# Routing inside the time mixing: scatter of four tiles per turn into a region per expert, tile rows fetched by address

## The chip, the cores and the metric

The kernel runs on one core of a Trainium2 chip. The metric is the time of one execution on the device, in microseconds (us). The engines are named as the profile names them: PE (TensorE, matmul), PEld (its weight loads), DVE (VectorE), ACT (ScalarE), POOL (GpSimd) and SP (SyncE, which here only issues DMAs). PSUM is the memory that PE writes, SBUF the memory that the other engines work in, and a DMA is a transfer that an engine's queue issues.

## The reference, cut to what matters

```python
x = L0_attn_inputs                                   # 16 sequences x 256 tokens x 128
x = _layernorm(x + _L0_attn_ref(x, ...))             # RWKV time mixing and channel mixing
x = _layernorm(x + _L0_ffn_ref(x, ...))              # 8 experts, each token to one of them
x = _layernorm(x + _L1_attn_ref(x, ...))
x = _layernorm(x + _L1_ffn_ref(x, ...))              # soft mixture of experts

def _L0_ffn_ref(x, router_w, router_b, w1, b1, w2, b2):
    logits = jnp.einsum('bsd,de->bse', x, router_w) + router_b
    top1 = jnp.argmax(jax.nn.softmax(logits, axis=-1), axis=-1)
    out = jnp.zeros_like(x)
    for i in range(8):
        h = jnp.einsum('bsd,df->bsf', x, w1[i]) + b1[i]
        a, g = jnp.split(h, 2, axis=-1)
        y = jnp.einsum('bsh,hd->bsd', a * jax.nn.sigmoid(g), w2[i]) + b2[i]
        out = out + jnp.where((top1 == i)[..., None], y, 0.0)
    return out
```

The 4096 tokens are 32 tiles of 128 rows. Only the expert that a token chose has to be computed for it.

## The kernel before, in words

The kernel is a row of blocks. In each block every engine runs its own program, the engines meet only at semaphores, and a block begins when all engines have ended the one before.

1. **Time mixing and channel mixing** (layer 0, `step` of L322, L368, L463, L561 and L696). Two sequences (`u` = 0 and 1, four tiles) make a turn, and there are 8 turns. `pipeline` (L303) runs the steps -2 to 8. Step s works on four parts of four turns at once: N (norm of the input, turn s+2), M (time mixing, turn s+1), C (channel mixing, turn s) and R (router, turn s-1). Three steps are written out at either end and five run in a loop. Each engine has its parts in a fixed order. In DVE's step the exponents come first (L600), then the norm's moments for N, then `weighted_values` (L658): `take_values`, the scan `run_state` (L621), `kept_part`, `both_parts`, `inverse`, first for `u` = 0 and then for `u` = 1, and between them `save_logits` (L654) for R. Then come the second sum of C for `u` = 0 (`gated`, L687 and L691, with its moments), the first sums of M for both `u` (L679) and the second sum for `u` = 1. POOL turns moments into `rstd` and `shift` (`to_rstd`, L549, four small operations for each norm) and adds `x01` (L578). ACT applies the norms (L459).
2. **Routing** (L761). When all 32 tiles have their logits, DVE finds each token's expert for all tiles at once, PE counts by two matmuls (L816, L817), DVE works out for each token a row of `sorted_x` in DRAM (`slot_of`, L804) and for each tile of `sorted_x` its expert (`tile_expert`). The experts' rows stand behind one another, each expert's filled up to a whole tile. POOL then issues 32 indirect DMAs (L828), one for each tile of `xa`, each of which writes 128 rows to the rows that `slot_of` names. `sorted_x`, 40 tiles, was filled with zeros by one DMA in the second step of the time mixing (L342).
3. **Experts** (L885). 39 tiles of `sorted_x` are worked off, two to a step, 20 steps, 18 of them in 9 passes of a loop. SP's step (L895) issues in this order: the two tiles `xg` for the step after next (L900), the two experts' weights `w1` for the step after next (L914; the expert's number is read into a register first, L913), the two results `y_rows` (L909). PE transposes `xg`, multiplies by `w1` (L947) and, one step later, by `w2` (L937). DVE makes `hidden` (L1006) and `y_rows` (L998); each `y_rows` waits until the store of the one before from the same buffer has landed.
4. **Layer 1** (L1162) fetches each tile's expert rows from `sorted_y` by `slot_of` and computes the rest.

Of the kernel before, what the change touches and what calls it, by code (L numbers as in the profile page):

```python
# [73 lines left out]
def two_layer_kernel(nc, x_in, vecs_in, rows_in, consts_in, w, out):  # L74
# [19 lines left out]
    sorted_x = nc.dram_tensor("sorted_x", [XTILES * P, D], F32, kind="Internal").ap()  # L94
# [3 lines left out]
    with ctx:  # L98
# [47 lines left out]
        logits = sb("logits", [P, TILES, E])  # L146
        slot_of = sb("slot_of", [P, TILES], I32)
        tile_expert = sb("tile_expert", [P, XTILES], I32)

# [8 lines left out]
        pool_passed = sem("pool_passed")  # L158
        scattered = sem("rows_scattered")
# [84 lines left out]
        def bufs(name, shape, dt=F32, scope=rw):  # L244
# [41 lines left out]
            turned3 xa_cols_ready logits_ready take_ready xa_saved""".split()}  # L286
        borders_set = sem("borders_set", rwkv_sems)
# [14 lines left out]

        def pipeline(eng, step):  # L303
# [7 lines left out]
            for s in range(-2, 1):  # L311
                step(live(s), *place(s))
            with eng.Fori(0, TURNS - 3) as i:
                step(FULL, i + 3, i + 2, i + 1, i)
# [3 lines left out]
        with nc.Block() as block:  # L318

            @block.sync  # L320
            def _(sp):
                def step(parts, n, m, c, r):  # L322
# [10 lines left out]
                    if "R" in parts:  # L333
                        for u in range(U):
                            sp.wait_ge(R["normed3_ready"][u], r * NT + NT)
                            sp.dma_start(xa[:, bass.ds((r * U + u) * NT, NT), :], normed3[u][:, :, :]
                                         ).then_inc(R["xa_saved"][u], 16)

                    if parts == "NM":

                        sp.wait_ge(zero_made, 1)
                        sp.dma_start(sorted_x.rearrange("(t p) d -> p t d", p=P),  # L342
                                     zeros[:, :].unsqueeze(1).to_broadcast([P, XTILES, D])).then_inc(zeroed_sem, 16)
# [10 lines left out]
                pipeline(sp, step)  # L354

            @block.tensor
            def _(pe):
# [10 lines left out]
                def step(parts, n, m, c, r):  # L368
# [10 lines left out]
                    def receptance(u):  # L379
# [8 lines left out]
                        last.then_inc(R["rc_ready"][u], 1)  # L388

# [51 lines left out]
                    if "N" in parts:  # L441
                        for u in range(U):
# [3 lines left out]
                            turn(bank(u, 1), normed1[u], R["turned1"][u])  # L446
                    if "M" in parts:
# [4 lines left out]
            def _(act):  # L452
                def normalise(k, t, u, src, dst):
                    rstd, shift = norms[k][1:]
                    act.wait_ge(R[f"rstd{k}"][u], t + 1)
                    if k == 3:
                        act.wait_ge(R["xa_saved"][u], t * 16 + 16)
                    for j in range(NT):
# [82 lines left out]
            def _(pool):  # L541
# [6 lines left out]

                def to_rstd(p, k, e, t, u):  # L549
# [11 lines left out]
                def step(parts, n, m, c, r):  # L561
# [3 lines left out]
                    if "N" in parts:  # L565
                        for u in range(U):
                            to_rstd(p1, 1, EPS_TM, n, u)
                    if "C" in parts:
# [6 lines left out]
                    if "M" in parts:  # L575
                        for u in range(U):
                            pool.wait_ge(R["x1_ready"][u], m + 1)
                            pool.tensor_tensor(x01[u][:, :, :], x_res[u][:, :, :], x1[u][:, :, :], ALU.add  # L578
                                               ).then_inc(R["x01_ready"][u], 1)

# [3 lines left out]
            def _(dve):  # L584
                dve.wait_ge(borders_set, 4 * U)

                for u in range(U):
                    dve.sem_inc(R["normed1_ready"][u], NT)
                    dve.sem_inc(R["x01_ready"][u], 1)
                    dve.sem_inc(R["xa_saved"][u], 16)  # L590

# [59 lines left out]
                def save_logits(r):  # L651
                    for u in range(U):
                        dve.wait_ge(R["logits_ready"][u], r + 1)
                        dve.tensor_tensor(logits[:, bass.ds((r * U + u) * NT, NT), :],  # L654
                                          bank(u, 0, T, T + NT * E).rearrange("p (j e) -> p j e", e=E),
                                          router_b[:, :].unsqueeze(1).to_broadcast([P, NT, E]), ALU.add)

                def weighted_values(q, m, between):  # L658
# [5 lines left out]
                    between()  # L664
                    take_values(m, 1)
                    received0 = receive(q, m, 0)
                    state1 = run_state(q, m, 1)
                    mixed_values(q, 0, received0)
                    kept1 = kept_part(q, m, 1, state1)
                    both1 = both_parts(q, 1, kept1)  # L670
                    inverse(q, 1, both1)
# [3 lines left out]
                def first_sum(q, m, u):  # L675
# [6 lines left out]
                    stats(q, 2, x1, u)  # L682
# [13 lines left out]
                def step(parts, n, m, c, r):  # L696
# [6 lines left out]
                    if "N" in parts:  # L703
# [3 lines left out]
                        qn.close()  # L707
                    if "M" in parts:
                        weighted_values(qm, m, lambda: save_logits(r) if "R" in parts else None)
                    elif "R" in parts:  # L710
                        save_logits(r)
                    if "C" in parts:
                        second_sum(qc, c, 0)
                    if "M" in parts:
                        for u in range(U):
                            first_sum(qm, m, u)
                        qm.close()
# [981 lines left out]
```

## Time and profile before

| | us |
|---|---|
| median of 3 runs (lowest, highest) | 795.32 (794.84, 797.07) |
| the profiled execution's own time | 797.27 |
| its span, first to last instruction | 795.1 |
| PE, DVE, ACT, POOL busy in the span | 640.0, 463.1, 367.9, 237.0 |

The profile covers one execution. All times below are counted from its first instruction. The time mixing lies at 15 to 234 us, the routing at 234 to 287, the experts at 287 to 418, layer 1 after that. A row of the timeline gives start, length, engine, line and tiles, and in brackets how long the engine was idle before and what ended it; "xN" rows hold N instructions of one kind in a row. SPq rows are DMA issues: their length is the issuing, not the transfer.

### The profile page before, as it was taken

The page shows a single profiled execution, that of the slowest core. Times are in us where ns is not written, and L with a number is a line of the kernel's source. Part 1 is how long each engine was busy: PE and PEld are TensorE (multiplying, and loading weights), DVE is VectorE, ACT ScalarE, POOL GpSimd, SP SyncE. Part 2 cuts the span into 40 slices and gives each one's busy share as a digit, 9 for nine tenths or more (in the row PEclk, how much of TensorE's full clock was granted, in tenths as well). Part 3 has the DMA queues.
Part 4 walks back from the last instruction along what each step waited for, and adds up shares of the span by engine and source line. Part 5 has one row for each costly group of instructions (what it writes and reads, how often), then busy time and mean ns, then how long its engine had stood idle before and what let it go on. Part 6 is the DMA issues. An engine that isn't in the chain of part 4 may idle for free. (4 is left out here: it accounts for less than half of the span.)

```text
span 795.1 us, 14117 instructions
## 1 busy us (share of the span) xinstructions
PE 640.0 (80%) x3959; PEld 516.3 (65%) x3960; DVE 463.1 (58%) x1343; ACT 367.9 (46%) x818; POOL 237.0 (30%) x474
## 2 busy tenths in 40 slices
PE   0489999999650009999992579999999999999995
PEld 0378888888550009999981357777777777777774
DVE  2578898888332004444442456777777777777642
ACT  0557778887330005444431124555544555555442
POOL 1234433343315720000003333333333333332200
PEclk9879999999775559999995579999999999999999
DMA  4542101100000134767750000000000000000000
GB/s 117 172 140 73 37 17 40 40 26 27 14 14 36 51 132 144 229 202 224 211 189 20 7 7 7 14 14 13 13 13 13 13 13 13 13 14 8 7 7 14
DMA packets 44717, 46.93 MB, mean 59 GB/s; under 512 B 4816, under 2 KB 36880, under 8 KB 44688
## 3 DMA queue, kind: packets, MB, share of 16 engines
q1 hardware_dynamic: 42128, 41.57, 17.3%
q0 software_dynamic: 2048, 4.20, 1.7%
q10 hardware_dynamic: 512, 0.82, 0.4%
q8 instruction: 13, 0.21, 0.1%
q14 instruction: 16, 0.13, 0.1%
HBM read 35.10 MB, written 9.37 MB: 56 GB/s over the span
## 5 line engine op out<-in xcount | busy, mean ns | idle before, releaser
L1006 DVE SCALAR_TENSOR_TENSOR hidden<-banks,b_cols,gate 128x128 f32<-128x128 f32 x156 | 43.9, 345 | 83.2 <-ACT gate L976 65.1
L947 PE MATMUL banks<-xg_cols,w 128*128 128x128 f32 x624 | 78.4, 280 | 3.3 <-DMA w<-w_dram 3.0
L947 PEld LDWEIGHTS banks<-xg_cols,w 128*128 128x128 f32 x624 | 74.2, 195 | 5.1 <-issue 5.1
L976 ACT ACTIVATE gate<-banks,b_cols 128x128 f32<-128x128 f32 x156 | 44.5, 368 | 62.4 <-PE banks L947 62.4
L1200 PE MATMUL banks<-ffn_w,act_cols 128*128 128x128 f32 x512 | 66.2, 278 | 0.7 <-ACT act_cols L1351 0.7
L1200 PEld LDWEIGHTS banks<-ffn_w,act_cols 128*128 128x128 f32 x512 | 60.8, 192 | 8.4 <-issue 6.8
L1194 PE MATMUL banks<-slots_cols,ffn_w 128*128 128x512 f32 x128 | 64.1, 606 | 0.8 <-ACT slots_cols L1366 0.8
L1351 ACT ACTIVATE act_cols<-banks 128x512 f32<-128x512 f32 x64 | 38.2, 597 | 26.9 <-PE banks L1194 26.9
L360 PE MATMUL banks<-consts,normed 128*128 128x128 f32 x96 | 19.3, 314 | 38.5 <-ACT normed L459 38.5
L553 POOL TENSOR_TENSOR rstd<-mean_var,eps 128x2 f32<-128x2 f32 x48 | 10.3, 214 | 130.0 <-DVE mean_var L598 130.0
L937 PE MATMUL banks<-w,hidden 128*128 x312 | 42.1, 278 | 2.1 <-DVE hidden L1006 1.9
L360 PEld LDWEIGHTS banks<-consts,normed 128*128 128x128 f32 x96 | 12.0, 155 | 44.3 <-ACT normed L459 43.6
L1399 POOL MEMSET v_rows<- 128x2 f32 x2 | 0.2, 101 | 136.1 <-POOLq L1021 136.1
L937 PEld LDWEIGHTS banks<-w,hidden 128*128 128x128 f32 x312 | 37.9, 192 | 3.7 <-issue 3.6
L957 PE MATMUL banks<-consts,b_rows 64*128 64x64 f32 x1 | 0.3, 334 | 49.0 <-PEq L761 49.0
L365 PE MATMUL banks<-h_cols,cm_Wk_now 128*128 128x256 f32 x128 | 39.5, 391 | 0.0
L366 PE MATMUL banks<-h_cols,cm_Wk_before 128*128 128x256 f32 x128 | 39.2, 389 | 0.0
L828 POOL DMA_INDIRECT sorted_x<-xa,slot_of x32 | 30.9, 966 | 22.7 <-DVE slot_of L804 13.3
L1426 POOL TENSOR_TENSOR rstd_b<-mean_var_b,eps 128x2 f32<-128x2 f32 x16 | 3.1, 195 | 115.1 <-DVE mean_var_b L1495 115.1
L556 POOL TENSOR_TENSOR rstd<-rstd,neg_half 128x2 f32<-128x2 f32 x48 | 34.6, 720 | 4.0
L1415 POOL DMA_INDIRECT y_got<-sorted_y,y_idx x32 | 32.4, 1012 | 11.2 <-issue 7.3
L1390 ACT ACTIVATE combine<-banks 128x1024 f32<-128x1024 f32 x16 | 16.4, 1023 | 40.8 <-PE banks L1311 40.8
(224 smaller groups left out, 1621.3 us busy)
## 6 DMA issues: line engine op xcount, KB each, us to landing
w<-w_dram SPq DMA_DIRECT2D x40, 512.0 KB, 4.4
sorted_x<-zeros SPq DMA_DIRECT2D x1, 2560.0 KB, 10.6
xg<-sorted_x SPq DMA_DIRECT2D x40, 64.0 KB, 2.3
sorted_y<-y_rows SPq DMA_DIRECT2D x39, 64.0 KB, 3.9
x_in_rows<-x_dram SPq DMA_DIRECT2D x16, 128.0 KB, 2.1
x_res<-x_dram SPq DMA_DIRECT2D x16, 128.0 KB, 2.2
xa<-normed SPq DMA_DIRECT2D x16, 128.0 KB, 2.0
out_dram<-final SPq DMA_DIRECT2D x16, 128.0 KB, 1.8
```

The source lines that it names most:

```text
L360: last = pe.transpose(dst[:, j * P:(j + 1) * P], src[:, j, :], ident)
L365: pe.matmul(dst, now[:, lo:hi], h[:, 1:T + 1], start=True, stop=False)
L366: return pe.matmul(dst, before[:, lo:hi], h[:, 0:T], start=False, stop=True)
L556: p.step(pool.tensor_tensor(rstd[u][:, :], rstd[u][:, :], neg_half[:, 0:NT], ALU.pow))
L937: last = pe.matmul(dst, hidden[u][:, c, :], w2[:, bass.ds(e2, 1), c, :].squeeze(1), start=(c == 0), stop=(c == XC - 1))
L947: last = pe.matmul(bank(u, k, c * P, (c + 1) * P), w1[parity][u][:, lo:lo + P], xg_cols[u][:, :], start=True, stop=True)
L976: act.activation(gate[u][:, c, :], bank(u, 2, c * P, (c + 1) * P), ACT.Sigmoid, bias=b1_cols[:, bass.ds(e1 * GC + XC + c, 1)]).then_inc(ga ...
L1006: last = dve.scalar_tensor_tensor(hidden[u][:, c, :], bank(u, 1, c * P, (c + 1) * P), b1_cols[:, bass.ds(e1 * GC + c, 1)], gate[u][:, c, : ...
L1194: pe.matmul(banks[:, 6 + c % 2, :], ffn_w1[:, c * P:(c + 1) * P], slots_cols[ub][:, :], start=True, stop=True).then_inc(S["hid_ready"][ub], 1)
L1200: last = pe.matmul(banks[:, 6, s * D:(s + 1) * D], act_cols[ub][:, c, s * P:(s + 1) * P], ffn_w2[:, c, :], start=(c == 0), stop=(c == HC - 1))
L1351: act.activation(act_cols[ub][:, c, :], banks[:, 6 + c % 2, :], ACT.Gelu).then_inc(S["gelu_ready"][ub], 1)
L1415: pool.indirect_dma_start(y_got[u][:, j, :], None, sorted_y, bass.IndirectOffsetOnAxis(ap=y_idx[u][:, j:j + 1], axis=0)).then_inc(S["y_gat ...
```

## The change

The routing block is taken out. Each turn is routed in its own step of the time mixing, as part of R. `sorted_x` now has a region of 33 tiles for each of the 8 experts and 8 spare tiles behind them. `place[:, TURN_TILES, :]` keeps, for each expert, the next free row of its region. In step s DVE finds the experts of the turn's four tiles by four small operations that stand between those of `weighted_values` (with one multiplication handed to POOL), PE counts by five small matmuls (`ranks`), DVE adds the running counts (`places`), and POOL, at the end of its step, works out the 512 rows and issues the turn's four indirect DMAs. Their source is `stage`, a copy of `normed3` that SP makes by two more DMAs. `pipeline` writes out one step more at the front and loops over one fewer.

At the end of the block DVE works out for each of the 40 tiles its expert and, new, its first row (`tile_row`), and SP writes 128 rows of zeros behind each expert's last row, at an address read from `end_row`. The big DMA of zeros shrinks to the 8 spare tiles. In the expert block SP reads `tile_row` into a register before each `xg` load, and DVE turns the region rows into rows of `sorted_y` (`slot_of`) before its loop.

```diff
+    REGION = TILES * P + P
+    SPARE = XTILES - TILES
+    SORTED_ROWS = E * REGION + SPARE * P
...
+        def follows(turn):
+            return not isinstance(turn, int) or turn > 0
@@ SP, time mixing
                         for u in range(U):
                             sp.wait_ge(R["normed3_ready"][u], r * NT + NT)
                             sp.dma_start(xa[:, ...], normed3[u][:, :, :]).then_inc(R["xa_saved"][u], 16)
+                        if follows(r):
+                            sp.wait_ge(scattered, r * 16 * TURN_TILES)
+                        for u in range(U):
+                            sp.dma_start(stage[u][:, :, :], normed3[u][:, :, :]).then_inc(stage_ready[u], 16)
...
+                sp.wait_ge(end_rows_ready, 1)
+                for e in range(E):
+                    row = sp.value_load(end_row[0:1, e:e + 1], min_val=0, max_val=E * REGION - P)
+                    sp.dma_start(sorted_x[bass.ds(row, P), :], zeros[:, :]).then_inc(zeroed_sem, 16)
@@ PE, behind the last matmuls of C and N, ahead of time_mixing_out(1)
+                    def ranks():
+                        pe.wait_ge(chosen_ready, r + 1)
...
+                        pe.matmul(dst(0), upper_bf[:, :], chosen[:, :, :].rearrange("p t e -> p (t e)"),
+                                  start=True, stop=False, skip_group_check=True)
+                        for t in range(TURN_TILES):
+                            last = pe.matmul(dst(t + 1)..., ones_bf[:, :], chosen[:, t:t + 1, :]...)
+                        last.then_inc(ranks_ready, 1)
@@ POOL, step (the N norms stand ahead, those of C and M between)
+                    if "R" in parts:
+                        pool.wait_ge(candidates_ready, r + 1)
+                        pool.tensor_tensor(preferred[:, :, :], candidate[:, :, :], ..., ALU.mult
+                                           ).then_inc(preferred_ready, 1)
...
+                    if "R" in parts:
+                        q = Chain(pool, pool_place, r, 6)
+                        pool.wait_ge(places_ready, r + 1)
+                        q.step(pool.tensor_tensor(own_place[:, :, :], place[:, 0:TURN_TILES, :],
+                                                  chosen[:, 0:TURN_TILES, :], ALU.mult))
...
+                        if follows(r):
+                            settle(pool, scattered, r * 16 * TURN_TILES, pool_passed)
+                        pool.tensor_copy(slot_now[:, :], own_place[:, :, 0]).then_inc(slots_ready, 1)
...
+                        for u in range(U):
+                            settle(pool, stage_ready[u], r * 16 + 32, pool_passed)
+                            for j in range(NT):
+                                pool.indirect_dma_start(sorted_x, ...slot_now[:, t:t + 1]...,
+                                                        stage[u][:, j, :], None).then_inc(scattered, 16)
@@ DVE, new functions (their places in weighted_values are shown in the rows below)
+                def best_logit(q):
+                    q.wait(2)
+                    q.step(dve.tensor_reduce(best[:, :], logits[:, :, :], AX, ALU.max))
+                def candidates(q):
+                    q.wait(3)
+                    dve.tensor_tensor(candidate[:, :, :], logits[:, :, :], best..., ALU.is_ge
+                                      ).then_inc(candidates_ready, 1)
+                def first_candidate(q, r):
+                    dve.wait_ge(preferred_ready, r + 1)
+                    q.step(dve.tensor_reduce(first_best[:, :], preferred[:, :, :], AX, ALU.max))
+                def choice(q):
+                    q.wait(4)
+                    dve.tensor_tensor(chosen[:, 0:TURN_TILES, :], first_best..., preference..., ALU.is_equal
+                                      ).then_inc(chosen_ready, 1)
+                def places(r):
+                    dve.wait_ge(ranks_ready, r + 1)
+                    dve.tensor_tensor(place[:, :, :], bank(1, 0, ...), place[:, TURN_TILES:TURN_TILES + 1, :]...,
+                                      ALU.add).then_inc(places_ready, 1)
@@ DVE, step
                     elif "R" in parts:
-                        save_logits(r)
+                        save_logits(qr, r)
+                        best_logit(qr)
+                        candidates(qr)
+                        first_candidate(qr, r)
+                        choice(qr)
...
+                    elif "R" in parts:
+                        places(r)
                     if "C" in parts:
                         second_sum(qc, c, 1)
@@ SP, experts
+                def row_of(turn, u):
+                    return sp.value_load(tile_row[0:1, bass.ds(turn * U + u, 1)], min_val=0, max_val=SORTED_ROWS - P)
...
-                            sp.wait_ge(xg_turned[u], s + 3)
-                            sp.dma_start(xg[u][:, :], sorted_x[bass.ds(((s + 2) * U + u) * P, P), :]
+                            row = row_of(s + 2, u)
+                            settle(sp, xg_turned[u], s + 3, sp_passed)
+                            sp.dma_start(xg[u][:, :], sorted_x[bass.ds(row, P), :]
```

DVE, in the loop of the time mixing, from the logits of a turn to the end of `weighted_values`. Before:

```order
L654 TENSOR_TENSOR logits<-banks,router_b 128x16 [waits logits_ready1]
L614 TENSOR_TENSOR take<-take,banks 128x2x256 [waits exps_ready1]
L643 SCALAR_TENSOR_TENSOR frac<-r_tanh,frac 128x256 [waits r_done0]
L621 SCALAR_TENSOR_TENSOR state<-keep_state,take 128x512 [waits exps_ready1,take_ready1]
```

And of the change, as far as the inverse for `u` = 1:

```order
L777 TENSOR_REDUCE best<-logits 128x4 [waits vec_r]
L758 SCALAR_TENSOR_TENSOR frac<-r_tanh,frac 128x256 [waits r_done0]
L781 TENSOR_TENSOR candidate<-logits,best 128x32 [waits vec_r]
L736 SCALAR_TENSOR_TENSOR state<-keep_state,take 128x512 [waits exps_ready1,take_ready1]
L763 TENSOR_TENSOR y_cols<-frac,recip 128x256 [waits vec_m]
L744 TENSOR_TENSOR frac<-state,keep_out 128x512 [waits vec_m]
L787 TENSOR_REDUCE first_best<-preferred 128x4 [waits preferred_ready]
L750 TENSOR_TENSOR frac<-frac,take 128x512 [waits vec_m]
L791 TENSOR_TENSOR chosen<-first_best,consts 128x32 [waits vec_r]
L754 RECIPROCAL recip<-frac 128x256 [waits vec_m]
```

Four operations are new here, and one of them, `first_best`, waits for POOL. A fifth, `place`, stands behind the first sum of `u` = 1.

POOL, in the loop, from the end of one turn to the start of the next. Before (the loop's end, then its start):

```order
L578 TENSOR_TENSOR x<-x_res,x 128x256 [waits x1_ready1]
L313 COMPARE_AND_BRANCH
L553 TENSOR_TENSOR rstd<-mean_var,eps 128x2 [waits var10]
L553 TENSOR_TENSOR rstd<-mean_var,eps 128x2 [waits var11]
L553 TENSOR_TENSOR rstd<-mean_var,eps 128x2 [waits var30]
```

And of the change:

```order
L666 TENSOR_TENSOR x<-x_res,x 128x256 [waits x1_ready1]
L671 TENSOR_TENSOR own_place<-place,chosen 128x32 [waits places_ready]
L682 CAST slot_now<-own_place 128x4 [waits rows_scattered]
L691 DMA sorted_x<-stage,slot_now 34816x128 [waits stage_ready0]
L691 DMA sorted_x<-stage,slot_now 34816x128
L691 DMA sorted_x<-stage,slot_now 34816x128 [waits stage_ready1]
L363 COMPARE_AND_BRANCH
L636 TENSOR_TENSOR rstd<-mean_var,eps 128x2 [waits var10]
L636 TENSOR_TENSOR rstd<-mean_var,eps 128x2 [waits var11]
L653 TENSOR_TENSOR preferred<-candidate,consts 128x32 [waits candidates_ready]
```

Seven small operations and four indirect DMAs now stand between the additions of one turn and the N norms of the next, and `preferred`, which DVE waits for, stands behind these norms.

SP, in the loop of the experts, one step from the `xg` loads to the first weight load. Before:

```order
L900 ISA [waits xg_turned0]
L900 DMA xg<-sorted_x 128x128
L900 ISA [waits xg_turned1]
L900 DMA xg<-sorted_x 128x128
L913 ISA [waits lin_ready0]
L913 TENSOR_LOAD tile_expert
L914 DMA w_00<-w_dram 128x1024
```

And of the change:

```order
L1003 TENSOR_LOAD tile_row
L990 ISA [waits xg_turned0]
L990 DMA xg<-sorted_x 128x128
L1003 TENSOR_LOAD tile_row
L990 ISA [waits xg_turned1]
L990 DMA xg<-sorted_x 128x128
L1006 REGISTER_ALU [waits lin_ready0]
L1006 TENSOR_LOAD tile_expert
L1007 DMA w_00<-w_dram 128x1024
```

Each `xg` load has a register load ahead of it, as each weight load had before.

## Rows read from the trace of the kernel before

**Rows 1.** Busy time by stage, the routing: length, PE, PEld, DVE, ACT, POOL, clock, DMA.
```profile
234.00:287.00 53.00, 0.64 (x3) 0.19 (x3) 8.97 (x24) 0.00 (x0) 30.90 (x32) 0.50 0.10 40
```

**Rows 2.** Timeline, from the last logits to the experts' first instructions.
```profile
238.01 0.43 DVE L784 COPY in_tile<-banks 128x256 f32<-128x256 f32 x1 [0.70 <-PE banks L817]
...
243.66 1.22 POOL L828 DMA_INDIRECT sorted_x<-xa,slot_of  x1 [13.26 <-DVE slot_of L804]
245.18 0.96 POOL L828 DMA_INDIRECT sorted_x<-xa,slot_of  x1 [0.30 <-issue]
...
283.05 0.95 POOL L828 DMA_INDIRECT sorted_x<-xa,slot_of  x1 [0.31 <-issue]
286.97 0.33 PE L957 MATMUL banks<-consts,b_rows 64*128 64x64 f32 x1 [49.00 <-PEq L761]
...
287.92 4.16 SPq L914 DMA_DIRECT2D w<-w_dram  x4
```

**Rows 3.** Timeline, the last two steps of the time mixing.
```profile
222.94 3.94 PE L437 MATMUL banks<-cm_wv,k_sq 128*128 128x128 f32 x32
...
230.20 0.19 POOL L558 TENSOR_TENSOR shift<-shift,rstd 128x2 f32<-128x2 f32 x1
...
233.59 0.17 DVE L654 TENSOR_TENSOR logits<-banks,router_b 128x16 f32<-128x16 f32 x1 [0.68 <-PE banks L421]
```

**Rows 4.** Timeline, one turn in the loop and the start of the next.
```profile
121.39 0.69 DVE L614 TENSOR_TENSOR take<-take,banks 128x512 f32<-128x512 f32 x1 [0.96 <-ACT take L471]
...
122.20 1.23 DVE L621 TENSOR_TENSOR_SCAN state<-keep_state,take 128x512 f32<-128x512 f32 x1
...
122.38 1.02 POOL L558 TENSOR_TENSOR shift<-shift,rstd 128x2 f32<-128x2 f32 x1
...
126.58 0.19 DVE L654 TENSOR_TENSOR logits<-banks,router_b 128x16 f32 x2
...
134.47 0.25 DVE L598 BATCH_NORM_AGGREGATE mean_var<-moments 128x2 f32<-128x6 f32 x2
...
139.25 0.88 ACT L459 ACTIVATE normed<-x,shift,rstd 128x128 f32<-128x128 f32 x2 [0.70 <-POOL shift L558]
...
140.18 0.44 PE L360 MATMUL banks<-consts,normed 128*128 128x128 f32 x2 [1.14 <-ACT normed L459]
...
140.57 1.44 POOL L578 TENSOR_TENSOR x<-x_res,x 128x256 f32<-128x256 f32 x2
...
144.91 1.23 DVE L621 TENSOR_TENSOR_SCAN state<-keep_state,take 128x512 f32<-128x512 f32 x1
```

**Rows 5.** Timeline, the experts: SP's issues and DVE's results, one pass and the next.
```profile
343.79 1.27 SPq L909 DMA_DIRECT2D sorted_y<-y_rows  x2
...
348.15 0.29 DVE L998 TENSOR_TENSOR y_rows<-banks,b_rows 128x128 f32<-128x128 f32 x1 [1.88 <-DMA sorted_y<-y_rows]
...
348.79 2.83 SPq L909 DMA_DIRECT2D sorted_y<-y_rows  x2
...
352.18 0.92 SPq L900 DMA_DIRECT2D xg<-sorted_x  x2
...
354.03 1.50 SPq L914 DMA_DIRECT2D w<-w_dram  x2
...
355.73 1.28 SPq L909 DMA_DIRECT2D sorted_y<-y_rows  x2
```

**Rows 6.** The weight load's line: duration of one issue, ns min/median/max.
```profile
L914 SPq DMA_DIRECT2D w<-w_dram x40: 337/338/742, 287.9 to 409.1; - x40
```

**Rows 7.** DMA issues of the page: size in KB, median us from issue to landing.
```profile
xa<-normed SPq DMA_DIRECT2D x16, 128.0 KB, 2.0
...
sorted_x<-xa,slot_of POOLq DMA_INDIRECT x32, 2.2
```

**Rows 8.** Timeline, the start of the time mixing.
```profile
14.82 0.10 POOL L544 MEMSET h_cols<- 128x1 f32 x1 [13.63 <-POOLq L188]
...
15.23 0.38 SPq L326 DMA_DIRECT2D x_in_rows<-x_dram  x1
```

More of the change, by code:

```diff
@@ L145, in two_layer_kernel @@
         xa = sb("xa", [P, TILES, D])
-        logits = sb("logits", [P, TILES, E])
         slot_of = sb("slot_of", [P, TILES], I32)
         tile_expert = sb("tile_expert", [P, XTILES], I32)
+        tile_row = sb("tile_row", [P, XTILES], I32)
+        place_f = sb("place_f", [P, TILES])
+        first_of = sb("first_of", [P, TILES])
+        of_expert = sb("of_expert", [P, TILES, E])
+        moved = sb("moved", [P, E])
+        moved_by = sb("moved_by", [P, TILES])
         consts_in_sem = sem("consts_loaded")
@@ L309, in live @@
                 return "".join(part for part, t in zip(FULL, place(s)) if 0 <= t < TURNS)
-            for s in range(-2, 1):
+            for s in range(-2, 2):
                 step(live(s), *place(s))
-            with eng.Fori(0, TURNS - 3) as i:
-                step(FULL, i + 3, i + 2, i + 1, i)
+            with eng.Fori(0, TURNS - 4) as i:
+                step(FULL, i + 4, i + 3, i + 2, i + 1)
             for s in range(TURNS - 2, TURNS + 1):
@@ L547, in _ @@
                     pool.memset(state[u][:, 0:1], 0.0).then_inc(borders_set, 1)
+                pool.memset(chosen[:, TURN_TILES, :], 0.0).then_inc(borders_set, 1)
+                for e in range(E):
+                    pool.memset(place[:, TURN_TILES, e:e + 1], float(e * REGION)).then_inc(borders_set, 1)
+                    pool.memset(region[:, e:e + 1], float(e * REGION)).then_inc(borders_set, 1)
                 def to_rstd(p, k, e, t, u):
@@ L659, in weighted_values @@
+                def weighted_values(q, m, qr, r):
                     take_values(m, 0)
@@ L716, in step @@
                             first_sum(qm, m, u)
+                            if u == 1 and "R" in parts:
+                                places(r)
+                            stats(qm, 2, x1, u)
                         qm.close()
+                    elif "R" in parts:
+                        places(r)
                     if "C" in parts:
@@ L1014, in _ @@
                     dve.sem_inc(y_stored[u], 16)
+                c = Chain(dve, vec_moved)
+                wide = [P, TILES, E]
+                preference = consts[:, C_FIRST:C_FIRST + E]
+                c.wait(c.step(dve.tensor_tensor(of_expert[:, :, :], first_of[:, :].unsqueeze(2).to_broadcast(wide),
+                                                preference.unsqueeze(1).to_broadcast(wide), ALU.is_equal)))
+                c.wait(c.step(dve.tensor_tensor(of_expert[:, :, :], of_expert[:, :, :],
+                                                moved[:, :].unsqueeze(1).to_broadcast(wide), ALU.mult)))
+                c.wait(c.step(dve.tensor_reduce(moved_by[:, :], of_expert[:, :, :], AX, ALU.add)))
+                dve.tensor_tensor(slot_of[:, :], place_f[:, :], moved_by[:, :], ALU.add)
                 expert_pipeline(dve, step)
```

207 lines of the change are left out of this document (117 added, 90 removed).

## The prediction

> **What bounds the kernel now.** I read the busy time by stage first. In the 53 us from 234 to 287 PE works 0.64 us, DVE 9 us, and POOL 30.9 us on 32 instructions [rows 1]: a hole in the kernel in which POOL alone works. The timeline of that stretch gives the order [rows 2]. The last logits are there at 233.76 [rows 3]. Some 9.9 us go into the table of rows (233.76 to 243.66). Then POOL issues 32 indirect DMAs, one every 1.26 us (0.96 and 0.30 of pause), the last of which ends at 284.00. The next block's first PE instruction comes at 286.97 and its first weight load at 287.92. Nothing else stands on the path there, so what leaves this stretch leaves the kernel.
>
> The change moves work into two stages where the reader has to see a closed chain rather than a busy share. In the time mixing a turn takes 144.91 - 122.20 = 22.71 us [rows 4], and the chain around it is tight: DVE works without a pause from `take` (which ACT's exponentials release, idle 0.96) to the moments of C at 134.72; POOL makes three norms in a row from there, and ACT starts the last at 139.25, released by POOL; PE's transposes of it wait 1.14 us for ACT; ACT's next work on it leads to the next `take`. PE is busiest, yet it is PE that waits. So a microsecond on DVE ahead of 134.72 is a microsecond for each turn.
>
> In the experts a pass of the loop (two steps) takes 355.73 - 343.79 = 11.94 us [rows 5], and there too one chain closes: SP issues `y_rows` at 343.79; DVE waits 1.88 us until that store has landed and writes the next at 348.15; by DVE's order `hidden` and the second `y_rows` follow; SP, which issued a first store at 348.79, has to wait with its second (the pair takes 2.83); then come two `xg` loads at 352.18, two weight loads at 354.03, and only then the next `y_rows` at 355.73. SP's issues are links of this chain.
>
> **The change part by part.** *Start.* SP's first load of x waits for POOL's memsets: eight of them and the signal lie within 15.23 - 14.82 = 0.41 us [rows 8]. There are 17 more, at 0.41/8 = 0.05 us each at most, since the signal lies in the 0.41 too: +0.6 us (bounds 0.3 and 0.9). The smaller DMA of zeros gains nothing, because nothing in the time mixing waits for it.
>
> *DVE in a turn.* Four small operations come ahead of 134.72; the fifth, `place`, delays only a norm for which POOL is not yet free. Two small ones in a row take 0.19 us together [rows 4], one alone 0.17 [rows 3]. They stand between operations that wait for each other and partly fill those pauses. I take 0.09 each, 0.35 a turn (bounds 0 and 0.7), over the six turns in which M and R run together: +2.1 us.
>
> *POOL in a turn.* Let T be the start of DVE's first `take`, 121.39 in one turn and 144.10 in the next. POOL ends its additions at 142.01, T - 2.1 [rows 4]. Seven small operations of about 0.19 us [rows 3] that mostly wait for each other take about 1.9 us, four indirect DMAs 5.05, so POOL is free at T + 4.8. It then makes the two N norms, 1.5 us each (three of them lie between 134.72 and 139.25), and `preferred`: done at T + 8.1 without a hindrance. DVE wants it for `first_best` behind logits (T + 5.2), a `take`, a scan and operations like them, some 3.5 us: at T + 8.7. That is 0.6 us to spare. But POOL's `shift` that met DVE's scan took 1.02 us instead of 0.19 and ended with it, at 123.40 [rows 4]. The second scan falls on the moved N norms: about 0.9 us. If the first scan and the two operations behind it hold up the indirect DMAs as well, another 1.2 to 1.5. So DVE waits between 0.3 and 1.8 us for POOL; I take 1.0, since the trace shows the first hindrance and not the second. It concerns the four turns in which N, M and R all run and a scatter stands ahead: +4 us (bounds 1 and 7). Behind `first_best` are all of `u` = 1's values, the moments of C and so the whole chain of the turn.
>
> The Trainium skill has a rule for this in "SBUF — State Buffer", section "Who interferes with whom": VectorE and GpSimd share a pair of SBUF ports, a VectorE instruction with two SBUF inputs contends with a GpSimd instruction that reads SBUF, and whoever starts first holds the pair for its whole instruction. The stretched `shift` agrees with it; no run here shows an indirect DMA beside such an instruction. Taken literally it holds DVE up as well during the indirect DMAs, which is a rival below.
>
> PE's five matmuls stand ahead of one for which DVE, busy until 135.9, does not wait; if it did they would cost the turn some 0.5 us. SP's two copies to `stage` wait for the last turn's scatter in the middle of a step, when SP's next load is not yet due; ACT needs `normed3` free only later in that step.
>
> *The end of the time mixing.* PE's products of C end at 226.88 in the last but one step [rows 3], the counting matmuls follow, and DVE adds `places` before its second sum: +0.6 us. POOL, free at 230.39 before, is free at 231.0 and issues that turn's scatter from 232.9 to 238.0. The last logits, at 234.4, have to wait for it, since `preferred` stands behind it on POOL: 238.3. One hop to PE and back cost DVE 0.70 us of idle time [rows 2], so `place` is ready at about 239.9. The last `stage` copies wait until the scatter before has landed, 238.0 + 2.2, and land 2.0 us later [rows 7], at 242.3; four indirect DMAs end at 247.4, and with the 2.97 us that the block's end took before (284.00 to 286.97) the next block would begin at 250.4. SP is later: from 241.3 on it issues eight DMAs of zeros, each with a register load. In a weight pair the second issue ends 1.50 us after the first began [rows 5], one issue takes 0.34 [rows 6], so a load with its issue is 1.16 us: 8 x 1.16 = 9.3, to 250.6, and a block change of 0.6 us gives 251.2. Before, that was 286.97: -35.8 us. Bounds: -33.4, if SP's end costs the 2.97 as well, and -37.5, if SP's loads are quicker.
>
> *Start of the experts.* Each of the first `xg` loads has a register load more, while 2 MB of weights are under way: +0.5 us (0 to 1.5).
>
> *Experts.* Two `xg` issues take 0.92 us, so 0.56 to the second; with a register load this becomes 1.16 as for weights: +0.60 a load, 1.2 a step. On the chain, between the late second store and the next first store, SP passes through two `xg` loads once for each pass: +1.2 us a pass, nine passes: +10.8. Lower bound: SP's waits with its second stores (0.35 and 1.91 us beyond the 0.92 of a pair without a wait) take up 2.26 of the 2.4 us, +0.14 a pass, 1.3 in all. Upper bound: both steps pay, 18 x 1.2 = 21.6. I take 10.8, because the late store of 348.79 is released by DVE and not by SP's own speed, and the store that DVE waits for is issued behind the weights in any case.
>
> *Hidden.* DVE's table of `tile_row` (about 4.5 us from 240) ends ahead of SP; without that cover it would be 4.5 us. DVE's `slot_of` in the expert block ends long before the first `hidden`, 10 us after the block's start.
>
> *Sum:* 0.6 + 2.1 + 4 - 35.8 + 0.5 + 10.8 = -17.8 us. The span of 795.1 becomes 777.3, the profiled execution of 797.27 becomes 779.5. That execution was 1.95 us above the median of the runs; from 795.32 I get 777.5.
>
> **The rivals.** *Experts hidden.* SP's waits take up the row loads: -17.8 - 9.5, 768 us. For it speaks that SP waits 2.26 us a pass; against it that most of this wait is part of the chain.
>
> *DVE and POOL lock each other out.* Each of the three two-input DVE operations that start beside the scatter waits for up to one indirect DMA (0.96 us) and delays POOL in turn: about 2.5 us on DVE's chain and 1.8 of waiting for POOL, for five turns +21 instead of +6: 793 us at its worst, 785 with half of the locks. Against it: where the two met at 122.38, POOL waited, and the scan of 122.20 is as long as the next at 144.91 [rows 4]; for it, that no DVE row there starts inside an indirect DMA.
>
> *Slower.* The expert loop pays in each of its 18 steps. It decides at (35.8 - 0.6 - 6.1 - 0.5)/18 = 1.6 us a step, that is if a register load with its wait costs 0.8 us instead of 0.60 and no wait of SP takes any of it. At 1.8 us a step the time is 799 us.
>
> *The scatter is not hidden.* If POOL falls behind and each of seven turns pays its scatter of 5.05 us in place of the 6.1 for all, 35 us come back: 807 us. Against it: POOL's new work, some 7 us, brings it to about 17 of a turn's 22.7, of which norms and additions take (6 x 1.5 + 1.44) 10.4 now.
>
> **How the numbers follow.** Chances: the forecast 0.53, experts hidden 0.20, lock 0.17, slower 0.07, not hidden 0.03. A measurement of this kernel tells about 0.3% from no change, 2.4 us. The first two cases are faster, and so is the lock but for its worst end (0.03, the same): 0.87 faster, 0.03 the same, 0.10 slower. The likeliest case has its own range of 771 to 784 (POOL's 1 to 7 us, the block's end at -33.4 to -37.5, 0.9 to 1.5 us a pass). The range of 766 to 790 takes in the first two and the half-locked third; what it leaves out holds some 0.18.
>
> **What would show it.** Right: the stretch without PE between the last logits and the expert block's first instruction shrinks from 53 to about 17 us, its end is SP's eight DMAs; the loop's turn takes about 24 us, with DVE idle ahead of `first_best`, released by POOL; a pass of the experts takes 13.1 us, with PE waiting for weights. Wrong: DVE's scans or products grow longer beside the scatter; the turn stays at 22.7; a pass stays at 11.9, or exceeds 14.

## The result, and the profile after

The changed kernel takes 782.66 us (median of 4 runs, 780.31 to 783.29) against 795.08 for the kernel before in the same comparison: a ratio of 0.9836, interval 0.9807 to 0.9864. The forecast was 777.5 with a range of 766 to 790. The profiled execution took 783.03 us; its span is 781.2, 13.9 less than before. By stage (us in the two profiled executions; the columns are cut at the same instructions):

| stretch | before | after | difference | predicted |
|---|---|---|---|---|
| SP's first load of x | 15.23 | 15.47 | +0.2 | +0.6 |
| six turns of the loop, scan to scan | 136.1 | 144.8 | +8.7 | +6.1 |
| from there to the last logits | 43.4 | 44.85 | +1.5 | +0.6 |
| last logits to the experts' first PE instruction | 53.4 | 16.5 | -36.9 | -36.4 |
| experts | 133.1 | 149.3 | +16.2 | +11.3 |
| layer 1 | 375.0 | 371.4 | -3.6 | 0 |

Layer 1 is not touched by the change; its stretch lay between 371.4 and 375.4 in the profiles of all the kernels below, with no clear tie to their edits. What moves it no run shows; I count its 3.6 us as luck.

The timeline of the changed kernel from the last logits on (start, length, engine, line, tiles; in brackets the idle time before and what ended it):

```profile
244.02 0.17 DVE L771 TENSOR_TENSOR logits<-banks,router_b 128x16 f32<-128x16 f32 x1 [0.68 <-PE banks L496]
...
247.11 0.95 POOL L691 DMA_INDIRECT sorted_x<-stage,slot_now  x1 [0.30 <-issue]
248.08 0.27 POOL L653 TENSOR_TENSOR preferred<-candidate,consts 128x32 f32<-128x32 f32 x1
248.38 0.19 DVE L787 TENSOR_REDUCE first_best<-preferred 128x4 f32<-128x32 f32 x1 [3.74 <-POOL preferred L653]
...
249.36 1.12 SPq L391 DMA_DIRECT2D stage<-normed  x2
...
252.01 8.05 SPq L413 DMA_DIRECT2D sorted_x<-zeros  x8
...
256.35 0.96 POOL L691 DMA_INDIRECT sorted_x<-stage,slot_now  x1 [0.30 <-issue]
260.50 0.34 PE L1051 MATMUL banks<-consts,b_rows 64*128 64x64 f32 x1 [11.35 <-PEq L368]
```

Where [rows 2] show 32 indirect DMAs after the last logits, there are seven: three that were still due from the turn before, with `preferred` waiting behind them as foreseen, and the last turn's four behind the copies to `stage`, the last of which ends at 257.31. SP's eight zeros end at 260.06, and PE begins 0.44 us later.

One turn in the loop, where [rows 4] show the same places:

```profile
124.06 0.69 DVE L729 TENSOR_TENSOR take<-take,banks 128x512 f32<-128x512 f32 x1 [0.52 <-ACT take L549]
...
124.80 1.10 POOL L691 DMA_INDIRECT sorted_x<-stage,slot_now  x1 [1.05 <-issue]
...
124.87 1.23 DVE L736 TENSOR_TENSOR_SCAN state<-keep_state,take 128x512 f32<-128x512 f32 x1
...
126.20 1.45 POOL L691 DMA_INDIRECT sorted_x<-stage,slot_now  x1 [0.30 <-issue]
...
129.21 0.96 POOL L691 DMA_INDIRECT sorted_x<-stage,slot_now  x1 [0.30 <-issue]
...
130.48 1.23 POOL L637 TENSOR_SCALAR shift<-mean_var 128x2 f32<-128x2 f32 x1
...
134.24 0.25 POOL L653 TENSOR_TENSOR preferred<-candidate,consts 128x32 f32<-128x32 f32 x1
...
134.52 0.19 DVE L787 TENSOR_REDUCE first_best<-preferred 128x4 f32<-128x32 f32 x1 [1.92 <-POOL preferred L653]
```

DVE waits 1.92 us for `preferred` here, 1.40, 1.09 and 1.40 in the three other turns with a scatter ahead. The DVE scan beside the scatter keeps its 1.23 us. On POOL `shift`, which meets the next scan, takes 1.23 us, and one indirect DMA beside two of DVE's products takes 1.45. The 1.10 of the scatter's first indirect DMA has nothing to do with DVE: the scatter that begins at 222.59, with DVE idle, opens with 1.10 us too.

The experts, SP's issues and one DVE wait, where [rows 5] show the same:

```profile
305.20 1.67 SPq L990 DMA_DIRECT2D xg<-sorted_x  x2
...
308.01 1.59 SPq L1007 DMA_DIRECT2D w<-w_dram  x2
...
309.80 0.91 SPq L999 DMA_DIRECT2D sorted_y<-y_rows  x2
...
311.72 1.65 SPq L990 DMA_DIRECT2D xg<-sorted_x  x2
...
314.18 0.29 DVE L1092 TENSOR_TENSOR y_rows<-banks,b_rows 128x128 f32<-128x128 f32 x1 [3.03 <-DMA sorted_y<-y_rows]
314.27 1.58 SPq L1007 DMA_DIRECT2D w<-w_dram  x2
...
316.06 1.47 SPq L999 DMA_DIRECT2D sorted_y<-y_rows  x2
...
319.05 1.68 SPq L990 DMA_DIRECT2D xg<-sorted_x  x2
```

A pair of stores without a wait takes 0.91 us, so SP waits 0.56 here in a whole pass of 13.85 us, where it waited 2.3 before [rows 5]. The first stores of the passes start at 281.73 and, eight passes on, at 393.00: 13.91 each. Before, the same count runs from 307.53 to 404.59, 12.13 each; the pass of 11.94 that the prediction read was one of the shorter ones. DVE now waits longer for its stores to land (41.3 us, where the same view has 22.0 before), because SP issues them later:

```profile
DVE y_rows L1092 <- DMA sorted_y<-y_rows: 41.3, 18, 3.2
PE banks L1031 <- DVE hidden L1100: 7.9, 13, 2.3
PE banks L1041 <- DMA w<-w_dram: 7.6, 9, 1.0
```

(The waits of this stretch: sum, times, longest.) The question for the experiments is thus double: is it the order on POOL that costs the turns 8.7 us, and do the row loads cost the experts 16 us as links of a chain, or because SP has become the bound?

### The profile page after: what moved, and what is told of

Read it like the earlier page. It is cut to its first block and busy times, and to the rows that moved or that the text cites. A ratio compares the mean times of both kernels' runs of the same rounds, so it can differ in the third digit from the quotient of the medians.

```text
span 781.2 us, 14624 instructions
## 1 busy us (share of the span) xinstructions
PE 647.0 (83%) x3997; PEld 521.1 (67%) x3998; DVE 464.1 (59%) x1378; ACT 368.6 (47%) x818; POOL 257.2 (33%) x555
## 5 line engine op out<-in xcount | busy, mean ns | idle before, releaser
L1041 PE MATMUL banks<-xg_cols,w 128*128 128x128 f32 x624 | 80.0, 283 | 8.1 <-DMA w<-w_dram 7.6
L1031 PEld LDWEIGHTS banks<-w,hidden 128*128 128x128 f32 x312 | 38.3, 193 | 11.8 <-issue 11.6
L1092 DVE TENSOR_TENSOR y_rows<-banks,b_rows 128x128 f32<-128x128 f32 x39 | 11.4, 291 | 50.2 <-DMA sorted_y<-y_rows 41.3
L636 POOL TENSOR_TENSOR rstd<-mean_var,eps 128x2 f32<-128x2 f32 x48 | 11.9, 248 | 79.8 <-DVE mean_var L713 79.7
L691 POOL DMA_INDIRECT sorted_x<-stage,slot_now x32 | 33.5, 1045 | 13.7 <-issue 13.7
```

What stands on the lines that cost most here:

```text
L1031: last = pe.matmul(dst, hidden[u][:, c, :], w2[:, bass.ds(e2, 1), c, :].squeeze(1), start=(c == 0), stop=(c == XC - 1))
L1041: last = pe.matmul(bank(u, k, c * P, (c + 1) * P), w1[parity][u][:, lo:lo + P], xg_cols[u][:, :], start=True, stop=True)
```

## The experiments

All ratios are to the kernel before, with its runs of the same comparison (medians 793.97 to 794.97).

**1. SP's row loads moved into its waits.** The loads of the next step's rows stand ahead of the stores, their `xg` loads behind.

```diff
                             load_w1(s + 2, h, u)
+                    rows = [row_of(s + 3, u) for u in range(U)]
                     for u in range(U):
                             sp.wait_ge(y_rows_ready[u], s + 2)
                             sp.dma_start(sorted_y[...], y_rows[u][:, :])...
+                    load_xg(rows, s + 1)
```

> The changed kernel, with SP's two row loads of a step moved ahead of its waits for the two y_rows (their xg loads stay behind the stores). SP issues as much as before. Theory 1, the prediction's: SP waits for the second store, and only the row loads that stand between this late store and the next first store cost time; there are none left, so a pass of the experts goes from 13.85 us back to 11.9 to 12.4 and the run to 765 to 770. Theory 2: SP has hardly a wait left (0.6 us a pass) and is the bound by the sum of what it issues; moving work inside its step gives back at most that 0.6: a pass of 13.2 to 13.9 us, a run of 777 to 783. Theory 3, the transfers themselves are slower (rows in eight regions, weights under way): no change, 783.

774.49 us, 0.9759 (0.9718 to 0.9800). SP's issues in its loop:

```profile
308.87 0.91 SPq L1000 DMA_DIRECT2D sorted_y<-y_rows  x2
310.13 0.97 SPq L987 DMA_DIRECT2D xg<-sorted_x  x2
312.00 1.56 SPq L1010 DMA_DIRECT2D w<-w_dram  x2
315.06 0.91 SPq L1000 DMA_DIRECT2D sorted_y<-y_rows  x2
316.33 0.96 SPq L987 DMA_DIRECT2D xg<-sorted_x  x2
```

Not one store waits any more, and yet a pass takes 13.08 us (282.68 to 374.21 in seven). A chain through DVE would have put a wait into SP; there is none, so SP is the bound: theory 2, though the gain is a little larger than it allowed. Of a step of 6.19 us only some 3.4 are the three pairs; the gap of 1.50 us between weights and stores holds two row loads, against 0.20 where there is none: 0.65 us each, used address included.

**2. The row loads made twice.**

```diff
+                            row_of(s + 2, u)
                             row = row_of(s + 2, u)
```

> The changed kernel, with each row load of the expert loop made twice (the first result is not used). If SP is the loop's bound by the sum of its issues, nothing hides them: two loads more in each step at 0.60 to 0.65 us, a pass of 16.2 to 16.5 us instead of 13.85, ten passes' worth of it, a run of 804 to 808. If the loads count only on the way from the late second store to the next first store, as the prediction has it, one step in two pays: a pass of 15.1 us, 794 to 796. If SP had waits to spare, less.

800.30 us, 1.0068 (1.0044 to 1.0092).

```profile
311.49 0.91 SPq L1000 DMA_DIRECT2D sorted_y<-y_rows  x2
314.20 2.18 SPq L991 DMA_DIRECT2D xg<-sorted_x  x2
317.28 1.56 SPq L1008 DMA_DIRECT2D w<-w_dram  x2
319.06 0.92 SPq L1000 DMA_DIRECT2D sorted_y<-y_rows  x2
322.26 2.18 SPq L991 DMA_DIRECT2D xg<-sorted_x  x2
```

Both steps pay: a pass takes 15.69 us (seven from 295.79 to 405.63), 1.78 more. With the 0.65 of waits that went as well, that is 2.43 us, 0.61 for each of four loads; I had expected the price but not that there was still this wait to use up. The one-step-in-two reading would have given 15.1.

**3. The row fetch alone, in the kernel before.** DVE makes a table of the old rows, SP reads it.

```diff
+                then(dve.tensor_scalar(tile_row[:, :], tile_number, float(P), None, ALU.mult))
...
-                            sp.wait_ge(xg_turned[u], s + 3)
-                            sp.dma_start(xg[u][:, :], sorted_x[bass.ds(((s + 2) * U + u) * P, P), :]
+                            row = row_of(s + 2, u)
+                            settle(sp, xg_turned[u], s + 3, sp_passed)
+                            sp.dma_start(xg[u][:, :], sorted_x[bass.ds(row, P), :]
```

> The kernel before, with one part of the change alone: DVE makes a table of rows (128 times the tile's number, the same rows as before), and SP reads it into a register ahead of each xg load, with the same form of wait as in the changed kernel. Theory 1 as the prediction sized it: a pass of 13.1 us instead of 11.94, the run 795 + 11 = 806. Theory 2: as in the changed kernel, a pass of 13.8 us, 795 + 17 = 812. Theory 3: 795 to 797, since the tiles lie as before.

808.76 us, 1.0201 (1.0155 to 1.0247): 14.8 us more. A pass takes 13.76 us (eight from 306.62 to 416.68), the `xg` pair 1.64. With the tiles where they always lay the experts take 148.1 us, 15.0 more than before, where the changed kernel takes 16.2 more. So the row fetch makes nearly the whole loss, and at most about 1 us is left for the regions and their addresses in DRAM.

**4. `xg` issued by ACT,** behind ACT's copy of the `xg` before; SP keeps weights and stores.

```diff
+                    for u in range(U):
+                        if "T" in parts and more:
+                            load_xg(s + 3, u)      # act.value_load, act.dma_start
```

> The changed kernel, with the xg loads and their row loads issued by ACT, behind ACT's copy of the xg before, instead of by SP. Theories 1 and 2: SP loses some 3.6 us of a step's 6.9 and waits for y_rows again; the pass falls to 11.3 (PE's own work) to 12.0 us, the run to 764 to 769. Theory 3: a pass of 13.8 us and 783. If ACT, which has 5 us a pass of sigmoids and copies, is held up by its issues, the pass lies between, with PE waiting for DVE's hidden and not for weights.

788.67 us, 0.9940 (0.9913 to 0.9967): slower than the changed kernel, which neither theory had. Timeline, the issue to landing of all 40 `xg` loads, and one wait of DVE (262 to 408; sum, times, longest):

```profile
306.54 1.47 ACTq L1055 DMA_DIRECT2D xg<-sorted_x  x2
...
312.69 0.33 PE L1038 MATMUL banks<-consts,xg 128*128 128x128 f32 x1 [0.62 <-DMA xg<-sorted_x]
```

```profile
DMA to landing us min/median/max: 1.7/4.1/5.5
```

```profile
DVE hidden L1109 <- ACT gate L1064: 46.2, 35, 8.1
```

On SP's queue the loads were issued ahead of the weights and landed in 1.8 us (median); from ACT they are issued just behind the 512 KB weights that SP issues (306.08 and 306.54) and land in 4.1. A chain can then close: PE's transpose, ACT's copy, the next load into the same buffer, PE again; PE waits 17.0 us for `xg`, 6.1 of it once at the start. But the load on ACT's own queue is a rival: `gate` now stands behind ACT's two row loads and issues, and DVE waits for it 46.2 us in 35 waits, where it was 16.8 in 7 in the changed kernel. This run doesn't part the two. DVE's wait for stores fell to 0.4 us in all, so the load was taken off SP; what it met on ACT cost more. The test doesn't speak on SP; the next does.

**5. The stores issued by ACT instead,** at the end of its step.

```diff
-                            sp.wait_ge(y_rows_ready[u], s + 2)
-                            sp.dma_start(sorted_y[...], y_rows[u][:, :]).then_inc(y_stored[u], 16)
+                            act.wait_ge(y_rows_ready[u], s + 2)
+                            act.dma_start(sorted_y[...], y_rows[u][:, :]).then_inc(y_stored[u], 16)
```

> The changed kernel, with the stores of y_rows in the expert loop issued by ACT at the end of its step, instead of by SP; SP keeps the row loads, xg and the weights, in that order. Theory 2 (SP is the loop's bound by the sum of its issues): SP loses 0.91 us and the way to it, some 1.3 us of a step's 6.9, so that its step is about 5.6 us; PE, busy 11.7 us a pass, becomes the bound: a pass of 11.6 to 12.2 us, a run of 764 to 770. A rival, from the run in which ACT issued xg and these then landed behind the weights (4.1 us instead of 1.8): the stores land late, DVE waits for them more than before, and the pass stays at 13 us or more, 778 or more.

763.73 us, 0.9626 (0.9587 to 0.9664).

```profile
304.09 1.59 SPq L990 DMA_DIRECT2D xg<-sorted_x  x2
304.23 0.87 ACTq L1074 DMA_DIRECT2D sorted_y<-y_rows  x2
...
309.69 1.64 SPq L990 DMA_DIRECT2D xg<-sorted_x  x2
309.73 0.34 ACTq L1074 DMA_DIRECT2D sorted_y<-y_rows  x1
```

```profile
262.00:385.00 123.00, 112.92 (x968) 109.93 (x968) 54.12 (x191) 52.43 (x197) 0.00 (x0) 0.96 0.66 207
```

(Second fence: length, then busy PE, PEld, DVE, ACT, POOL, the clock, DMA.) The row loads are all still there, and a pass takes 11.51 us (seven from 292.73 to 373.29): SP is no longer the bound, and PE is busy 112.9 of 123 us.

**6. The same edit in the kernel before.**

> The kernel before, with the stores of y_rows in the expert loop issued by ACT at the end of its step: how much of what this edit gave the changed kernel was there to be had without the change. If the chain of store, DVE, hidden and SP held the old loop only a little above PE's own work, the pass goes from 11.94 to 11.5 us, as in the changed kernel with that edit, and the run from 795 to 789 to 792; then some 14 of the 19 us that the edit gave the changed kernel were the change's own row loads. If the store's landing sets the pass in either case, 795.

788.74 us, 0.9928 (0.9904 to 0.9952), a pass of 11.31 us (seven from 308.57 to 387.71). So some 6 of the 19 us that experiment 5 gave were there to be had without the change; about 13 were the change's own loss. Not all of it is back: with the same edit the experts take 131.3 us in the changed kernel and 127.0 in the one before.

**7. `preferred` on DVE.**

```diff
-                        pool.tensor_tensor(preferred[:, :, :], candidate[:, :, :], ..., ALU.mult
+                    dve.tensor_tensor(preferred[:, :, :], candidate[:, :, :], ..., ALU.mult
...
-                    q.step(dve.tensor_reduce(first_best[:, :], preferred[:, :, :], AX, ALU.max))
+                    q.step(dve.tensor_reduce(first_of[:, bass.ds(r * TURN_TILES, TURN_TILES)],
+                                             preferred[:, :, :], AX, ALU.max))
```

> The changed kernel, with the multiplication preferred made by DVE itself instead of by POOL, and first_best written by DVE where POOL copied it to before, so DVE waits for no more than the slots of the turn before. Theory A (order on POOL: preferred stands behind the scatter and the N norms): DVE's wait of 1.1 to 1.9 us ahead of first_best goes, one operation of 0.2 us comes; the turns of 24.3 to 25.2 us become 23.2 to 23.6; at the end DVE no longer waits 3.74 us for preferred, but the last scatter still waits for the copies to stage, so that end moves by less than 1 us: a run of 776 to 778. Theory B (what DVE has more to do is the cost): the turns stay at 24.5 to 25.3, 783 to 784. Theory C (DVE and POOL hold each other up at a shared access to SBUF while the scatter runs): the wait moves to other DVE operations beside the indirect DMAs, turns of 24.3 or more, 781 to 784.

POOL's copy of `first_best` goes with it, since DVE now writes `first_of` itself. 774.24 us, 0.9771 (0.9726 to 0.9817). Two scans a turn apart, and the two operations between:

```profile
122.44 1.23 DVE L732 TENSOR_TENSOR_SCAN state<-keep_state,take 128x512 f32<-128x512 f32 x1
...
129.51 0.18 DVE L783 TENSOR_TENSOR preferred<-candidate,consts 128x32 f32<-128x32 f32 x1
130.21 0.18 DVE L789 TENSOR_REDUCE first_of<-preferred 128x32 f32 x1
...
145.50 1.23 DVE L732 TENSOR_TENSOR_SCAN state<-keep_state,take 128x512 f32<-128x512 f32 x1
```

A turn takes 23.06 us, with the scatter in it as before and no wait ahead of `first_of`. The six turns take 138.73 us: 6.1 less than in the changed kernel (order on POOL, theory A) and 2.6 more than before (DVE's own operations, theory B's part; `preferred` with its 0.18 us a turn is now one of them). No wait moved to other DVE operations: theory C falls. The steps behind the loop gain 1.0 more (43.9 us to the last logits). The remaining 1.6 of the 8.7 us between the two spans lie in stretches that the edit doesn't touch: an earlier start, and experts of 147.2 us instead of 149.3, against a longer layer 1.

**8. Half of the zeros issued by ACT.**

> The changed kernel, with four of the eight DMAs of zeros at the end of the routing issued by ACT instead of SP. If SP's eight are the end of the block, as the prediction has it, and POOL's last indirect DMA (end at 257.3) costs little after its end, the experts begin up to 2.5 us sooner: 780. If POOL's scatter costs the 2.97 us after its end that it cost before, the block would end at 260.3 in place of 260.5: no change, 782.5.

782.73 us, 0.9860 (0.9821 to 0.9898): no change.

```profile
252.51 3.84 SPq L413 DMA_DIRECT2D sorted_x<-zeros  x4
...
256.85 0.97 POOL L696 DMA_INDIRECT sorted_x<-stage,slot_now  x1 [0.30 <-issue]
260.80 0.34 PE L1056 MATMUL banks<-consts,b_rows 64*128 64x64 f32 x1 [11.15 <-PEq L368]
```

SP is done at 256.35, POOL's last indirect DMA at 257.82, and PE begins 2.98 us after that, as it did before (2.97, [rows 2]). In the changed kernel POOL's end with the same 2.97 gives 260.28, SP's gives the 260.50 that PE shows: SP was the end by 0.2 us, and POOL stood right behind it.

**9. All of it:** 5, 7 and 8, and the last turn's scatter reads `xa` and has slots of its own.

> All three edits together (preferred on DVE, the stores of y_rows on ACT, the zeros split), and the last turn's scatter reads xa itself, into slots of its own, so that it waits neither for the copies to stage nor for the scatter before. If the causes are those named (POOL's order, SP's issues, the wait for stage), the gains add: 6 us in the turns, 17 in the experts, 2 to 4 at the end: 755 to 759. If one of them only uncovers the next bound, the sum is short by that part; each stage shows which.

758.48 us, 0.9555 (0.9514 to 0.9596). Turns of 138.73 us for six, as in 7. From the last logits (235.76) to the experts:

```profile
246.36 0.97 POOL L696 DMA_INDIRECT sorted_x<-xa,slot_last  x1 [0.30 <-issue]
250.30 0.34 PE L1063 MATMUL banks<-consts,b_rows 64*128 64x64 f32 x1 [12.82 <-PEq L369]
```

14.5 us instead of 16.5. The experts, to layer 1's first POOL instruction, take 133.8 us against 131.3 in experiment 5. What these 2.5 us are stays open; the passes are 11.8 instead of 11.5, and experiment 7 shows 2 us of difference in this stretch without an edit there.

## Why the prediction was right, and where it was off

**The hole** closed by 36.9 us, 36.4 foreseen, and this term carries the result. Its end is SP's eight DMAs, as foreseen, but with 0.2 us ahead of POOL's instead of the 0.8 that I had (251.2 against 250.4), so there was nothing to gain by moving them (experiment 8).

**The turns.** The mechanism was right: POOL comes to `preferred` after scatter and N norms, at T + 10.2, done at T + 10.4, where I had T + 8.1 without a hindrance; DVE is ready at T + 8.5 (T + 8.7 foreseen). The size was not: waits of 1.1 to 1.9 us instead of 1.0. Most of POOL's lateness is two pieces: the scatter's first DMA is issued 1.05 us after the operation before it, which I had not counted, and `shift` beside the second scan takes 1.23 us instead of 0.2, the hindrance that I had foreseen at 0.9. The four waits come to 5.8 us. The clock adds little. Between 141 and 147 us PE was busy 1.52 and 1.93 of 3 us, and the granted clock then fell to 0.5, the 1.2 GHz level instead of 2.4 (each row: window, length, busy PE, PEld, DVE, ACT, POOL, clock, DMA; the last two are 140 to 160 us of this kernel and of experiment 5):

```profile
141.00:144.00 3.00, 1.52 (x8) 0.80 (x6) 2.48 (x12) 1.75 (x4) 2.68 (x9) 1.00 0.00 0
144.00:147.00 3.00, 1.93 (x6) 1.50 (x7) 2.64 (x6) 2.53 (x6) 2.84 (x8) 0.57 0.00 0
147.00:150.00 3.00, 3.00 (x11) 2.44 (x10) 1.55 (x7) 2.97 (x9) 1.66 (x8) 0.50 0.57 175
140.00:160.00 20.00, 17.45 (x82) 14.62 (x81) 15.94 (x44) 13.96 (x33) 16.29 (x37) 0.83 0.16 52
140.00:160.00 20.00, 17.48 (x113) 15.29 (x112) 16.43 (x40) 17.10 (x42) 14.23 (x32) 1.00 0.16 52
```

From 140 to 160 it is 0.83 in the mean; before, and with `preferred` on DVE, 1.00. But in experiments 2, 4 and 5, which have the same order on POOL and waits of the same kind, it is 1.00 there as well, and their six turns take 144.2 us against 144.8: the fall costs some 0.6 us of the 8.7. DVE's own operations cost 2.6 us, 2.1 foreseen, and 0.5 in the last steps, 0.6 foreseen.

**The experts** are the step of the prediction that failed, though the time held. I took 10.8 "because the late store of 348.79 is released by DVE and not by SP's own speed": one step in two pays. In fact SP gave up its waits (2.3 us a pass, now 0.6 to 0.7) and became the bound, and then both steps pay. SP's own work grew by 1.78 (13.91 - 12.13) and the 1.65 of given-up waits, 3.4 us a pass, or 0.86 for each of four loads with address, wait and gaps. A load by itself costs what I had (0.60; 0.61 in experiment 2, 0.65 in experiment 1); the rest goes with the other form of the fetch and was not taken apart. Nine passes at 1.78 are 16.0 of the 16.2 measured. My upper bound (both steps, 21.6) was the right mechanism without the absorbed waits; my lower one had the absorption without the growth.

**The rivals.** *Experts hidden* and *lock* did not come true; experiment 7 decides on the lock. The rule of the Trainium skill that I set against the trace ("SBUF — State Buffer", section "Who interferes with whom") has two sides: that a transfer whose descriptors GpSimd writes can be starved by DVE agrees only in part, since one indirect DMA beside two of DVE's products took 1.45 us (126.20) and others beside such a product kept 0.96 (175.95, 200.36); that whoever begins first blocks the other does not show, since DVE's scan that began at 124.87 inside an indirect DMA kept its 1.23 us. *Slower* named the right picture, each of the 18 steps paying, but at 0.9 us net instead of 1.6. The span came out 3.9 us above the forecast: the experts' 4.9 and the turns' and last steps' 3.5, less layer 1's 3.6 and 0.9 at the start and in the hole. Layer 1's part is luck: without it the time would have been some 786 us, in the range but near its upper end. Of the 5.2 us between the medians most of the rest is that the profiled execution of before lay 1.95 us above its median and this one 0.4.

## What to carry to other kernels

When a queue's engine waits only a little in a loop, add up what it issues before adding to it: once its waits were used up here, every further microsecond counted in every step (experiment 2), and the profile showed it as longer DMA waits elsewhere (DVE's 41.3 us), not as a busy SP. An operation that a critical engine needs back within microseconds doesn't belong behind a long job on a slower engine, however small it is; here an operation of 0.25 us cost 6.1 us in the turns (DVE's waits for it come to 5.8). To relieve a queue, move what nobody waits for soon (the stores), not what must go ahead of bulk traffic (`xg`). The Trainium skill has a rule beside this in "Perfetto Trace Analysis", section "DMA Optimizations": in a loop it can pay to give inputs to one issuing engine and outputs to another. Experiments 5 and 6 agree (18.9 and 6.2 us), and experiment 4, which split the inputs instead, lost 6.0.

## What the runs showed of the hardware

- A register load ahead of a DMA cost SP more than the DMA's issue: 0.61 to 0.65 us (experiments 2 and 1), as the prediction had it from the weights' rows, against about 0.35 for the issue. It appears in the timeline only as a gap between issues.
- A 64 KB load landed in 1.8 us (median; 2.3 in the kernel before, 2.1 in experiment 1) when it was issued ahead of 1 MB of weights on the same queue, and in 4.1 from another queue beside them (experiment 4).
- Where POOL's indirect DMAs were the last of a block, PE began the next 2.97 to 2.98 us after their end (the kernel before, experiments 8 and 9); behind SP's DMAs it was 0.44 us in the changed kernel and 0.45 in experiment 7. What passes in this time no run shows.
